# A graph network kernel: output normalised one position later on ScalarE, inverse norm kept as a column of table x, residual constants in the bias product

## Chip, cores and metric

The kernel runs on one core of a Trainium2 chip. The metric is device time in microseconds (us) of one launch. In what follows PE is TensorE (PEld its weight loads), DVE is VectorE, ACT is ScalarE, POOL is GpSimd and SP is SyncE, which here only issues DMAs. A name with q behind it (DVEq, SPq) is the sequencer of that engine.

## Reference

There are 50000 nodes with 128 features and 12500 edges. A graph convolution adds to each node's own row the rows of its sources; a node without an incoming edge has degree 1 and only its own row.

```python
def _gcn_conv(x, W, b, src, dst, dinv):
    h = x @ W
    norm = dinv[src] * dinv[dst]
    agg = jax.ops.segment_sum(h[src] * norm[:, None], dst, num_segments=x.shape[0])
    agg = agg + (dinv * dinv)[:, None] * h
    return agg + b
...
x = _gcn_conv(node_embedding, W1, b1, src, dst, dinv)     # 128 -> 256
x = _l2norm(x)                                            # x / max(|x|, 1e-12)
def f(z):
    z1 = _gcn_conv(z, Wf1, bf1, src, dst, dinv)           # 256 -> 256
    z1 = _l2norm(z1)
    return _gcn_conv(z1, Wf2, bf2, src, dst, dinv) + z    # 256 -> 256
k1 = f(x)
k2 = f(x + 0.5 * k1)
k3 = f(x + 0.5 * k2)
k4 = f(x + k3)
x = x + (k1 + 2.0 * k2 + 2.0 * k3 + k4) / 6.0
out = _gcn_conv(x, W2, b2, src, dst, dinv)                # 256 -> 128
return _layernorm(node_embedding + out)
```

## The kernel before

The kernel has four parts. A **preparation** multiplies weight matrices with each other, so that a step of the solver is one product, and builds the bias operands. For each bias a loop in VectorE (L350 to L356) writes a masked row and its high and low part into `bias_y`, `bias_r`, `bias_d` or `bias_p`; a product of `ones_of` with such an operand then adds the bias to a whole 128x512 PSUM bank. Each fp32 product is made of three fp32r products, of a high and a low part of either side (`three_products`, L125).

The **dense part** computes every node as if it had no incoming edge. It has 40 iterations of 1280 rows, five lanes of 2x128 rows each. A tile of a lane goes through steps 0 to 5: step 0 is x times W1 with a norm behind it, step 1 the product `a1w`, steps 2 to 4 the products `nw1`, `nw2`, `nw` over 256 features with a norm behind each, and step 5 gives the residual stream R, its statistics and the output Y. An iteration is written out as 30 positions k, each one step of one lane, and the order is fixed:

```python
ORDER = [((j - OFF[l]) % STEPS, l, int(j < OFF[l])) for j in range(STEPS) for l in range(LANES)]   # OFF = (0, 1, 2, 4, 5)
```

Step 0 of the five lanes stands at positions 0, 6, 12, 23 and 29, step 5 at 1, 7, 18, 24 and 25; step 0 of a lane's next tile stands five positions behind its step 5. Each engine works at its own distance from k. TensorE transposes for k+1 and multiplies for k. ScalarE rounds the transposed block of k+1 to its high part (`high_part`: XH L655 or HI L657), squares for k-1 (L672, root L676), takes the deviation for k-2 (L684) and writes Y for k-3 (`normalised`, L694). VectorE makes U for k-1 (L732, L738) or R (L746, L751), the low part for k+1 (XL L718, LO L721), variance for k-1 (var L795), the scale S for k-2 (L769), also WS (L775), and the shift for k-3 (SL L803, shift L805). GpSimd works for k-2: at step 0 it makes XS = x times S (L829) and XK = x + kb (L852), at steps 1 to 3 the normalised direction WO or WE (L842), and running sums WS (L856, L860). TensorE then transposes WO, WE or WS. SyncE issues all plain DMAs: `inputs` stores x (k), `results` stores XS, WO, WE or WS (k-3), `outputs` stores Y (k-4). The tables that these stores fill (x, sx, w1, w2, w3, ws) are read in the edge part. The load of a lane's next x stands in `results` of its step 0, behind the store of XS.

GpSimd has extra work in three kinds of iterations. In the first ten behind iteration 0 (`set_rows`) it issues 20 indirect DMAs, and at position 29 makes two wide tensors `slot_xs` (L892) and `slot_xr` (L894) and stores them. In the next ten (`get_rows`) it issues ten indirect DMAs. The rest are plain.

The **edge part** corrects the 12500 nodes of edges in 100 tiles of 128, two at a time: 50 units in each of 10 rounds. GpSimd gathers rows of a table into GA (`gather`, L1169), VectorE makes SM, one where two edges have the same target (`matrices`, L1433), and TensorE sums with it. Round 0 gathers table x, round 1 table sx, and both are 132 wide. ZT, the units' own rows, is loaded from table x in two DMAs ahead of round 0 (the first covers six units), and WB (L1451) is where a unit reads it. VectorE signals `prepared` (L1412) when its preparation and the load of seg_bc are done, and GpSimd's gathers wait for that signal. Last the corrected rows are scattered into the output.

## Time and profile before

| | |
|---|---|
| median of 3 runs | 5555.6 us (5546.24 to 5565.11) |
| profiled execution, its own time | 5565.35 us |
| its span | 5563.8 us |
| mean granted clock of TensorE | 0.893 |
| busy PE, PEld, DVE, ACT, POOL | 77%, 66%, 66%, 53%, 61% |
| moved by DMA | 683.25 MB, mean 123 GB/s |

The dense part fills the span up to about 3045 us, the edge part the rest; its first gather starts at 3056.1 us. An iteration of the dense part lasts about 82 us with `set_rows`, 71 with `get_rows` and 68 to 69 plain. The granted clock is a share of full speed, 1.0 being 2.4 GHz and 0.5 being 1.2 GHz. A time in a view counts from the start of the span; idle time in brackets is that of the engine just ahead of the row, with what ended it.

### The profile page before, as it was taken

What the parts mean: (1) busy time and instruction counts of PE and PEld (TensorE: products, weight loads), DVE (VectorE), ACT (ScalarE), POOL (GpSimd) and SP (SyncE); (2) the same over time, 40 slices, a digit from 0 to 9 for tenths busy, and PEclk for the clock granted to TensorE, in tenths of its full rate; (3) what the DMA queues carried; (4) which work ended last, traced back from release to release, by engine and by line L of the source; (5) the groups of instructions that cost most, each with busy time, mean ns of one, the idle gap of its engine ahead of it and who ended that gap; (6) DMA issues with size and microseconds to landing.
All of it is one profiled execution on the core that took longest, in us unless ns stands there. A gap on an engine that the chain in (4) does not pass through costs nothing. (4 is left out here: it accounts for less than half of the span.)

```text
span 5563.8 us, 112548 instructions
## 1 busy us (share of the span) xinstructions
PE 4288.7 (77%) x26353; PEld 3692.4 (66%) x26353; DVE 3655.8 (66%) x10835; ACT 2967.7 (53%) x10502; POOL 3403.5 (61%) x3486
## 2 busy tenths in 40 slices
PE   5777878888888888888886766668777668665877
PEld 5777777777788888788885655545655554554466
DVE  5666666676667777777774656645755774888466
ACT  2555555555656666666663753346665556333632
POOL 3777777666664455445553545557866656776677
PEclk7998898999999999999997875579999989888998
DMA  2444443233323333333332422245555656555633
GB/s 71 124 116 125 121 117 121 106 111 109 110 106 113 114 114 116 116 114 117 116 113 99 106 66 81 80 119 168 147 149 177 167 154 192 153 160 152 183 104 89
DMA packets 577674, 683.25 MB, mean 123 GB/s; under 512 B 66856, under 2 KB 439867, under 8 KB 577430
## 3 DMA queue, kind: packets, MB, share of 16 engines
q1 hardware_dynamic: 516438, 537.87, 28.7%
q0 software_dynamic: 61120, 144.14, 11.2%
q8 instruction: 35, 0.57, 0.1%
q14 instruction: 81, 0.66, 0.0%
HBM read 254.30 MB, written 428.31 MB: 123 GB/s over the span
## 5 line engine op out<-in xcount | busy, mean ns | idle before, releaser
L1245 PE MATMUL AB<-CR,M 128*128 128x256 f32 (+1 forms) x2000 | 689.3, 430 | 479.1 <-ACT CR L1324 473.5
L672 ACT ACTIVATE square<-U 128x256 f32<-128x256 f32 x1600 | 652.6, 410 | 413.7 <-DVE U L738 388.2
L842 POOL TENSOR_TENSOR WO<-U,S 128x512 f32<-128x512 f32 x400 | 416.3, 1044 | 737.8 <-DVE S L769 637.4
L1245 PEld LDWEIGHTS AB<-CR,M 128*128 128x128 f32 x2000 | 357.0, 212 | 710.2 <-ACT CR L1324 690.4
L721 DVE TENSOR_TENSOR LO<-TB,HI 128x512 fp32r<-128x512 f32 x800 | 551.2, 689 | 412.5 <-ACT HI L657 409.0
L657 ACT CAST HI<-TB 128x512 fp32r<-128x512 f32 x800 | 465.6, 582 | 668.6 <-PE TB L132 656.8
L1240 PE MATMUL AB<-GA,SM 128*128 128x256 f32 (+1 forms) x2000 | 648.0, 410 | 192.6 <-DMA GA<-table_w,src_row 88.6
L1169 POOL DMA_INDIRECT GA<-table_w,src_row x600 | 589.3, 982 | 240.1 <-issue 142.0
L125 PE MATMUL MB<-nw_hi,LO 128*128 128x256 f32 x2400 | 693.2, 289 | 0.0
L125 PE MATMUL MB<-nw_lo,HI 128*128 128x256 f32 x2400 | 692.2, 288 | 0.0
L125 PE MATMUL MB<-nw_hi,HI 128*128 128x256 f32 x2400 | 689.6, 287 | 0.0
L1451 DVE TENSOR_TENSOR WB<-AB,ZT 128x512 f32<-128x512 f32 (+1 forms) x500 | 316.8, 634 | 419.3 <-ACT CR L1324 416.9
L1240 PEld LDWEIGHTS AB<-GA,SM 128*128 128x128 f32 x2000 | 385.2, 219 | 284.4 <-issue 107.9
L1348 ACT ACTIVATE SQ<-UB,shrunk 128x256 f32<-128x256 f32 x500 | 250.0, 501 | 514.2 <-DVE UB L1520 513.9
L1324 ACT COPY CR<-AB 1x256 f32<-1x256 f32 (+1 forms) x1000 | 331.3, 331 | 344.6 <-PE AB L1245 344.6
L125 PEld LDWEIGHTS MB<-nw_lo,HI 128*128 128x128 f32 x2400 | 476.5, 199 | 30.0
L125 PEld LDWEIGHTS MB<-nw_hi,LO 128*128 128x128 f32 x2400 | 478.0, 199 | 0.0
L125 PEld LDWEIGHTS MB<-nw_hi,HI 128*128 128x128 f32 x2400 | 473.9, 197 | 0.0
L738 DVE SCALAR_TENSOR_TENSOR U<-U,MB 128x512 f32<-128x512 f32 x600 | 408.2, 682 | 91.5 <-PE MB L125 84.4
L1433 DVE TENSOR_SCALAR SM<-seg_bc,seg_col 128x128 f32 (+1 forms) x1000 | 320.2, 368 | 44.3 <-issue 31.4
L132 PE MATMUL TB<-ident,WO 128*128 128x128 f32 x1600 | 271.2, 295 | 81.0 <-POOL WO L842 77.9
L620 PE MATMUL MB<-bias_d,ones_of 128*128 128x512 f32 x600 | 298.9, 498 | 12.0 <-DVE LO L721 10.5
(295 smaller groups left out, 13178.0 us busy)
## 6 DMA issues: line engine op xcount, KB each, us to landing
table_w<-WO SPq DMA_DIRECT2D x400, 256.0 KB, 2.0
table_w<-ZT SPq DMA_DIRECT2D x300, 256.0 KB, 2.6
B<-table_w SPq DMA_DIRECT2D x300, 256.0 KB, 4.8
table_w<-WE SPq DMA_DIRECT2D x200, 256.0 KB, 2.0
table_ws<-WS SPq DMA_DIRECT2D x200, 256.0 KB, 2.0
table_x<-xt SPq DMA_DIRECT2D x200, 132.0 KB, 1.7
table_sx<-XS SPq DMA_DIRECT2D x200, 132.0 KB, 1.7
xt<-in_x_dram SPq DMA_DIRECT2D x200, 128.0 KB, 2.2
```

The costliest lines, as they stand in the source:

```text
L125: mm = nc.tensor.matmul(out_, part(b), w_[:, b, :] if blocks > 1 else w_[:, :], start=start and m == 0, stop=stop and m == len(terms) - 1, ...
L657: nc.scalar.copy(HI[l][:, :, :, :], turn(k)[:, :].rearrange("p (b g r) -> p b g r", b=KB, g=G)).then_inc(high[l], 1)
L672: sq = nc.scalar.activation(square[l][:, g, :], of, ACT.Square, scale=SHRINK_OF[s], accum_out=norm2[l][:, g:g + 1])
L721: nc.vector.tensor_tensor(LO[l][:, :, :, :], turn(k)[:, :].rearrange("p (b g r) -> p b g r", b=KB, g=G), HI[l][:, :, :, :].bitcast(fp32), ...
L738: nc.vector.scalar_tensor_tensor(out=U[l][:, :, :], in0=U1[l][:, :, :], scalar=(3.0, 7.0, 11.0)[s - 2], in1=MB[l][:, :].rearrange("p (g h) ...
L842: nc.gpsimd.tensor_tensor(to[:, :, :], of[:, :, :], S[l][:, :].unsqueeze(2).to_broadcast([P, G, H]), ALU.mult).then_inc(w_done[l], 1)
L1169: pool.indirect_dma_start(out=GA[r][:, g, 0:width(s)], out_offset=None, in_=table_, in_offset=bass.IndirectOffsetOnAxis(ap=rows_[:, u * G ...
L1240: nc.tensor.matmul(AB[v % 2][:, g, 0:w], SM[v % 2][:, g, :], GA[v][:, g, 0:w], start=True, stop=False)
L1245: nc.tensor.matmul(AB[p][:, g, 0:w], M0[p][:, g, :], CR[1 - g][:, 0:w], start=False, stop=True).then_inc(summed, 1)
L1324: nc.scalar.copy(CR[g][0:1, 0:w], AB[p][0:1, g, 0:w]).then_inc(carried, 1)
L1433: ins = nc.vector.tensor_scalar(SM[p][:, g, :], seg_bc[:, bass.ds(u * (G * P) + g * P, P)], seg_col[:, bass.ds(u * G + g, 1)], None, ALU.i ...
L1451: nc.vector.tensor_tensor(WB[r][:, :, 0:w], AB[p][:, :, 0:w], ZT[:, bass.ds(u * G, G), 0:w], ALU.add).then_inc(own_added, 1)
```

## The change

Three things change in the dense part, and the edge part follows them.

The constants kb, which GpSimd added to x as XK, go into the bias product of step 5: `bias_p` holds kb in its first half, where it held zeros, and R reads x itself. XK is gone, and the next x of a lane can be loaded only when R has read the present one, so the load is now in a function `following`, at k-2 of step 5 instead of k-3 of step 0.

The inverse norm S0 is written into column D+1 of x (`xt`), which is 132 wide. XS, its table sx and its store are gone. The store of x waits for S0 and stands at k-3 instead of k. In the edge part round 1 gathers table x again, and SM is multiplied by the column D+1 of the gathered rows; so SM waits in round 1 for its gather. For the units' own rows that column of ZT is set to 1, behind both loads of ZT, and the signal `prepared` comes after that.

`normalised` (Y) moves on ScalarE from k-3 to k-4, and the store of Y from k-4 to k-5.

```diff
-    W_OF = {"x": XW, "sx": XW, "w1": H, "w2": H, "w3": H, "ws": H}
-    tables = {name: nc.dram_tensor(f"table_{name}", (T_ROWS - (E_PAD if w < H else 0), w), fp32).ap() for name, w in W_OF.items()}
+    W_OF = {"x": XW, "w1": H, "w2": H, "w3": H, "ws": H}
+    tables = {name: nc.dram_tensor(f"table_{name}", (T_ROWS, w), fp32).ap() for name, w in W_OF.items()}
...
-        bias_p = sb("bias_p", [P, G, 2, D], fp32r, dense)
+        bias_p = sb("bias_p", [P, 2, G, D], fp32r, dense)
...
-                for n, (of, to) in enumerate(((b1_bc, bias_y), (g1_bc, bias_r), (prod[:, 2, :], bias_d), (h_bc, bias_p))):
-                    w = D if n == 3 else H
+                for n, (of, to) in enumerate(((b1_bc, bias_y), (g1_bc, bias_r), (prod[:, 2, :], bias_d), (kb_bc[:, 0, :], bias_p),
+                                               (h_bc, bias_p))):
+                    w = D if n >= 3 else H
                     for g in range(G):
-                        to_g = to[:, 1, g, :] if n == 3 else to[:, g, :]
+                        to_g = to[:, n - 3, g, :] if n >= 3 else to[:, g, :]
...
-            S0 = [sb(f"S0_{l}", [P, G], fp32, c) for l in range(LANES)]
+            S0 = [xt[:, l, :, D + 1] for l in range(LANES)]
...
-                def inputs(i, k):
...
-                    if s == 0:
-                        wait_apart(sp, x_in[l], count(n, 16, 16))
-                        store(tables["x"], n, l, xt[:, l], t0_out, 2, 0)
...
                     if s == 0:
-                        wait_apart(sp, xs_done[l], count(n, 2, 1))
-                        store(tables["sx"], n, l, XS[l][:, :, :], t0_out, 2, 1)
-                        following = (n[0], n[1] + 1) if not isinstance(n[0], int) else (n[0] + 1, 0)
-                        if not isinstance(n[0], int) or following[0] < ITERS:
-                            wait_apart(sp, t0_out[l], count(n, 32, 32))
-                            wait_apart(sp, transposed[l], count(n, 5, 1))
-                            sp.wait_ge(xs_done[l], count(n, 2, 2))
-                            sp.dma_start(xt[:, l, :, 0:D], by_row(x, following, l)).then_inc(x_in[l], 16)
+                        wait_apart(sp, s_done[l], count(n, 10, 2))
+                        store(tables["x"], n, l, xt[:, l], t0_out, 1, 0)
...
+                def following(i, k):
...
+                    if s == 5:
+                        after = (n[0], n[1] + 1) if not isinstance(n[0], int) else (n[0] + 1, 0)
+                        if not isinstance(n[0], int) or after[0] < ITERS:
+                            wait_apart(sp, t0_out[l], count(n, 16, 16))
+                            wait_apart(sp, res_done[l], count(n, 2, 1))
+                            sp.dma_start(xt[:, l, :, 0:D], by_row(x, after, l)).then_inc(x_in[l], 16)
...
                 def position(i, k):
-                    inputs(i, k)
+                    following(i, k - 2)
                     results(i, k - 3)
-                    outputs(i, k - 4)
+                    outputs(i, k - 5)
...
-                    normalised(i, k - 3)
+                    normalised(i, k - 4)
...
-                        dve.wait_ge(xs_done[l], count(n, 2, 2))
                         wait(dve, y_done[l], count(n, 1, 0))
                         for g in range(G):
                             ins = nc.vector.scalar_tensor_tensor(
                                 out=R[l][:, g, :], in0=MB[l][:, (G + g) * D:(G + g + 1) * D], scalar=S0[l][:, g:g + 1],
-                                in1=XK[l][:, g, :], op0=ALU.mult, op1=ALU.add)
+                                in1=xt[:, l, g, 0:D], op0=ALU.mult, op1=ALU.add)
...
-                    if s == 0:
-                        pool.wait_ge(s_done[l], count(n, 10, 2))
-                        wait_apart(pool, t0_out[l], count(n, 32, 0))
-                        nc.gpsimd.tensor_tensor(XS[l][:, :, :], xt[:, l], S0[l][:, :].unsqueeze(2).to_broadcast([P, G, XW]),
-                                                ALU.mult).then_inc(xs_done[l], 1)
-                    elif s < 4:
+                    if 1 <= s < 4:
...
-                    if s == 0:
-                        pool.wait_ge(x_in[l], count(n, 16, 16))
-                        wait(pool, res_done[l], count(n, 2, 0))
-                        nc.gpsimd.tensor_tensor(XK[l][:, :, :], xt[:, l, :, 0:D], kb_bc[:, :, :].to_broadcast([P, G, D]),
-                                                ALU.add).then_inc(xs_done[l], 1)
...
-            GATHERED = ("x", "sx", "w1", "w1", "w2", "w2", "w3", "w3", "ws", "ws")
-            STORED = ("sx", "w1", "w1", "w2", "w2", "w3", "w3", "ws", "ws")
+            GATHERED = ("x", "x", "w1", "w1", "w2", "w2", "w3", "w3", "ws", "ws")
+            STORED = ("x", "w1", "w1", "w2", "w2", "w3", "w3", "ws", "ws")
...
-                            first = SLOT_ROW0 + (E_PAD if s in HOP_L else 0)
+                            first = SLOT_ROW0 + (E_PAD if s % 2 == 0 else 0)
...
-                    table_ = tables[GATHERED[s]][0:SLOT_ROW0 + (2 if s in (3, 5, 7, 9) else 1) * E_PAD, :]
-                    rows_ = src_row2 if s in (3, 5, 7, 9) else src_row
+                    table_ = tables[GATHERED[s]][0:SLOT_ROW0 + (2 if s % 2 else 1) * E_PAD, :]
+                    rows_ = src_row2 if s % 2 else src_row
...
                 dve.wait_ge(prepared, 13)
                 dve.wait_ge(seg_in, 16)
-                dve.sem_inc(prepared, 1)
+                dve.wait_ge(zt_in[0], 16)
+                dve.wait_ge(zt_in[1], 16)
+                nc.vector.memset(ZT[:, :, D + 1:D + 2], 1.0).then_inc(prepared, 1)
+                dve.wait_ge(prepared, 14)
...
+                        if s == 1:
+                            rounds = s * len(range(r, UNITS, RING))
+                            dve.wait_ge(src_in[r], (u - r) * (32 // RING) + (rounds + 1) * 32)
                         for g in range(G):
-                            ins = nc.vector.tensor_scalar(SM[p][:, g, :], seg_bc[:, bass.ds(u * (G * P) + g * P, P)],
-                                                          seg_col[:, bass.ds(u * G + g, 1)], None, ALU.is_equal)
+                            seg_row, seg_of = seg_bc[:, bass.ds(u * (G * P) + g * P, P)], seg_col[:, bass.ds(u * G + g, 1)]
+                            if s == 1:
+                                ins = nc.vector.tensor_scalar(SM[p][:, g, :], seg_row, seg_of, GA[r][:, g, D + 1:D + 2],
+                                                              ALU.is_equal, ALU.mult)
+                            else:
+                                ins = nc.vector.tensor_scalar(SM[p][:, g, :], seg_row, seg_of, None, ALU.is_equal)
```

On ScalarE, at positions 4 to 6 of the dense part, the rows before are these. A name with a number is that of a lane.

```order
L672 ACTIVATE square,norm_3<-U 128x256 [waits u_done3]
L672 ACTIVATE square,norm_3<-U 128x256
L676 ACTIVATE root<-norm_3 128x2 [waits squared3]
L137 ISA [waits stats_done1]
L694 ACTIVATE Y<-R,shift,SL 128x128 [waits y_out1]
L694 ACTIVATE Y<-R,shift,SL 128x128
L655 CAST XH<-TB 128x256 [waits transposed1]
```

Now there stand:

```order
L667 ACTIVATE square,norm_3<-U 128x256 [waits u_done3]
L667 ACTIVATE square,norm_3<-U 128x256
L671 ACTIVATE root<-norm_3 128x2 [waits squared3]
L650 CAST XH<-TB 128x256 [waits transposed1]
L664 REGISTER_ALU
L667 ACTIVATE square,norm_4<-U_4 128x256 [waits u_done4]
L667 ACTIVATE square,norm_4<-U_4 128x256
L671 ACTIVATE root<-norm_4 128x2 [waits squared4]
L137 ISA [waits stats_done1]
L689 ACTIVATE Y<-R,shift,SL 128x128 [waits y_out1]
L689 ACTIVATE Y<-R,shift,SL 128x128
L652 CAST HI<-TB 128x512 [waits transposed2]
```

The two halves of Y have moved behind XH and the next lane's squares and root, to directly ahead of the next HI.

On GpSimd, the end of a `set_rows` iteration (positions 24 to 29) reads before:

```order
L842 TENSOR_TENSOR WE<-U,S 128x512 [waits u_done2,s_done2,we_out2]
L856 TENSOR_TENSOR WS<-WO,WE 128x512 [waits w_done2]
L829 TENSOR_TENSOR XS<-xt,S_3 128x264 [waits s_done3,t0_out3]
L852 TENSOR_TENSOR XK<-xt,kb_bc 128x256 [waits res_done3,x_in3]
L892 TENSOR_TENSOR slot_xs<-slot_x,dinv 128x1320 [waits slot_x_in]
L894 TENSOR_TENSOR slot_xr<-slot_x,b_bc 128x1280
```

Now there stand:

```order
L829 TENSOR_TENSOR WE<-U,S 128x512 [waits u_done2,s_done2,we_out2]
L838 TENSOR_TENSOR WS<-WO,WE 128x512 [waits w_done2]
L874 TENSOR_TENSOR slot_xs<-slot_x,dinv 128x1320 [waits slot_x_in]
L876 TENSOR_TENSOR slot_xr<-slot_x,b_bc 128x1280
L882 DMA table_x<-slot_xs 128x10x132 [waits slot_scaled]
```

XS and XK, with the wait for S of step 0, are gone from between WS and the two wide tensors.

On VectorE, at the start of the edge part, where it ends its preparation and begins round 0, the rows before are:

```order
L1398 TENSOR_SCALAR pairs<-droot 128x100
L1407 TENSOR_SCALAR shrunk<-droot 128x100 x3
L1433 TENSOR_SCALAR SM<-seg_bc,seg_col 128x128 [waits prepared,seg_in]
L1433 TENSOR_SCALAR SM<-seg_bc,seg_col 128x128 x3
L1451 TENSOR_TENSOR WB<-AB,ZT 128x2x132 [waits zt_in0,carried]
```

Now there stand:

```order
L1380 TENSOR_SCALAR pairs<-droot 128x100
L1389 TENSOR_SCALAR shrunk<-droot 128x100 x3
L1396 MEMSET ZT 128x100 [waits zt_in0,zt_in1,seg_in,prepared]
L1427 TENSOR_SCALAR SM<-seg_bc,seg_col 128x128 [waits prepared]
L1427 TENSOR_SCALAR SM<-seg_bc,seg_col 128x128 x3
```

A write to ZT has come in, which waits for both its loads, and the first SM, like GpSimd's first gather, waits for the signal behind it.

## Rows read from the trace of the kernel before

**Rows 1.** Busy time by window: three iterations (us, PE, PEld, DVE, ACT, POOL, PEclk, DMA, GB/s).

```profile
436.90:518.90 82.00, 65.23 (x451) 60.30 (x451) 54.85 (x161) 43.04 (x167) 62.61 (x62) 0.90 0.42 121
1224.30:1295.10 70.80, 61.05 (x450) 55.42 (x450) 50.03 (x161) 42.78 (x166) 45.17 (x47) 0.98 0.31 112
2696.30:2765.00 68.70, 60.65 (x451) 55.42 (x451) 50.06 (x161) 42.99 (x166) 34.75 (x35) 0.98 0.32 115
```

**Rows 2.** Order of time, a plain iteration (start us, us, engine, line, operation).

```profile
2707.49 0.87 DVE L732 SCALAR_TENSOR_TENSOR U<-MB,S,bf_bc 128x256 f32<-128x256 f32 x2
2707.66 0.88 ACT L694 ACTIVATE Y<-R,shift,SL 128x128 f32<-128x128 f32 x2 [0.78 <-DVE shift L805]
...
2708.83 0.42 DVE L718 TENSOR_TENSOR XL<-TB,XH 128x256 fp32r<-128x256 f32 x1 [0.47 <-ACT XH L655]
...
2709.31 0.80 PE L608 MATMUL MB<-bias_y,ones_of 128*128 128x512 f32 x1 [1.32 <-DVE XL L718]
```

**Rows 3.** Order of time at the start of the edge part.

```profile
3056.12 1.01 POOL L1169 DMA_INDIRECT GA<-table_x,src_row  x1 [10.59 <-DVEq L1412]
...
3083.64 0.43 DVE L1451 TENSOR_TENSOR WB<-AB,ZT 128x264 f32<-128x264 f32 x1 [0.40 <-DMA ZT<-table_x]
```

**Rows 4.** Order of time in the preparation, VectorE.

```profile
46.45 0.29 DVE L354 TENSOR_SCALAR masked<-h_bc,mask 128x128 f32<-128x128 f32 x1
...
47.35 0.29 DVE L354 TENSOR_SCALAR masked<-h_bc,mask 128x128 f32<-128x128 f32 x1
```

**Rows 5.** Order of time at position 29 of a `set_rows` iteration.

```profile
507.33 0.63 POOL L829 TENSOR_TENSOR XS<-xt,S 128x264 f32<-128x264 f32 x1 [0.49 <-DVE S L769]
...
507.91 0.74 POOL L852 TENSOR_TENSOR XK<-xt,kb_bc 128x256 f32<-128x256 f32 x1
...
509.71 1.32 DVE L795 TENSOR_SCALAR var<-mv 128x2 f32<-128x2 f32 x1
...
510.96 2.92 POOL L894 TENSOR_TENSOR slot_xr<-slot_x,b_bc 128x1280 f32<-128x1280 f32 x1
...
511.73 2.18 DVE L805 SCALAR_TENSOR_TENSOR shift<-mv,SL 128x2 f32<-128x2 f32 x1
...
515.58 0.80 PE L608 MATMUL MB<-bias_y,ones_of 128*128 128x512 f32 x1 [3.38 <-DVE XL L718]
```

**Rows 6.** Order of time in the middle of the same iteration.

```profile
463.35 0.17 DVE L769 RECIPROCAL S<-clamped 128x2 f32<-128x2 f32 x1
...
464.58 1.06 POOL L842 TENSOR_TENSOR WO<-U,S 128x512 f32<-128x512 f32 x1
...
490.03 0.78 PE L132 MATMUL TB<-ident,WE 128*128 128x128 f32 x4 [2.27 <-POOL WE L842]
```

**Rows 7.** Order of time, the next place of Y in the plain iteration.

```profile
2722.70 0.57 ACT L657 CAST HI<-TB 128x512 fp32r<-128x512 f32 x1
...
2723.30 0.69 DVE L721 TENSOR_TENSOR LO<-TB,HI 128x512 fp32r<-128x512 f32 x1
...
2724.24 0.48 PE L620 MATMUL MB<-bias_d,ones_of 128*128 128x512 f32 x1
```

**Rows 8.** Order of time at the turn of the loop.

```profile
2764.41 0.42 DVE L718 TENSOR_TENSOR XL<-TB,XH 128x256 fp32r<-128x256 f32 x1 [0.40 <-ACT XH L655]
...
2765.63 0.59 ACT L657 CAST HI<-TB 128x512 fp32r<-128x512 f32 x1 [0.21 <-issue]
```

**Rows 9.** Order of time: R, and the transposes that need the lane's next x.

```profile
2700.91 0.61 DVE L746 SCALAR_TENSOR_TENSOR R<-MB,S,XK 128x128 f32<-128x128 f32 x2 [0.67 <-PE MB L125]
...
2705.31 0.38 PE L132 MATMUL TB<-ident,xt 128*128 128x128 f32 x2
```

**Rows 10.** DMA issues (KB each, median us from issue to landing).

```profile
xt<-in_x_dram SPq DMA_DIRECT2D x200, 128.0 KB, 2.2
```

**Rows 11.** Busy time by window at the load of ZT (columns as in the first group).

```profile
3044.80:3083.60 38.80, 18.73 (x102) 15.69 (x102) 16.32 (x68) 13.61 (x50) 20.65 (x24) 0.66 1.08 294
3044.80:3056.00 11.20, 0.00 (x0) 0.00 (x0) 3.40 (x19) 0.16 (x1) 0.73 (x3) 0.50 0.95 322
```

More of the change, by code:

```diff
@@ L176, in bass_gnn_rk4_resnorm @@
             mask = sb("mask", [P, 1], fp32, c)
-            masked = sb("masked", [P, 4, G, H], fp32, c)
+            masked = sb("masked", [P, 5, G, H], fp32, c)
             dsti = sb("dsti", [ET, 3, P], i32, c)
@@ L402, in bass_gnn_rk4_resnorm @@
             xt = sb("xt", [P, LANES, G, XW], fp32, c)
-            XS = [sb(f"XS{l}", [P, G, XW], fp32, c) for l in range(LANES)]
-            XK = [sb(f"XK{l}", [P, G, D], fp32, c) for l in range(LANES)]
             XH = [sb(f"XH{l}", [P, G, P], fp32r, c) for l in range(LANES)]
@@ L457, in bass_gnn_rk4_resnorm @@
             y_done = lane_sems("y_done")
-            xs_done = lane_sems("xs_done")
             w_done = lane_sems("w_done")
@@ L521, in store @@
                     sp.dma_start(by_row(table, n, l), of).then_inc(done[l], 16)
-                def inputs(i, k):
-                    if slot(i, k) is None:
-                        return
-                    s, l, n = slot(i, k)
-                    if s == 0:
-                        wait_apart(sp, x_in[l], count(n, 16, 16))
-                        store(tables["x"], n, l, xt[:, l], t0_out, 2, 0)
                 def results(i, k):
@@ L552, in results @@
                         store(tables["ws"], n, l, WS[l][:, :, :], we_out, 2, 1)
+                def following(i, k):
+                    if slot(i, k) is None:
+                        return
+                    s, l, n = slot(i, k)
+                    if s == 5:
[4 more added lines that the diff above has]
+                            sp.dma_start(xt[:, l, :, 0:D], by_row(x, after, l)).then_inc(x_in[l], 16)
                 def outputs(i, k):
@@ L571, in _ @@
                 for l in range(LANES):
-                    sp.wait_ge(t0_out[l], 32 * ITERS)
+                    sp.wait_ge(t0_out[l], 16 * ITERS)
                     sp.wait_ge(wo_out[l], 32 * ITERS)
@@ L762, in scale @@
                     dve.wait_ge(s_done[l], count(n, 10, 2 * s + 1))
-                    if s == 0:
-                        wait(dve, xs_done[l], count(n, 2, 0))
                     if s == 1:
@@ L768, in scale @@
                         dve.wait_ge(w_done[l], count(n, 3, s - 1))
-                    nc.vector.reciprocal((S if s else S0)[l][:, :], clamped[l][:, :]).then_inc(s_done[l], 1)
+                    nc.vector.reciprocal(S[l][:, :] if s else S0[l], clamped[l][:, :]).then_inc(s_done[l], 1)
                     if s == 4:
@@ L848, in sums @@
                     s, l, n = slot(i, k)
-                    if s == 0:
-                        pool.wait_ge(x_in[l], count(n, 16, 16))
-                        wait(pool, res_done[l], count(n, 2, 0))
-                        nc.gpsimd.tensor_tensor(XK[l][:, :, :], xt[:, l, :, 0:D], kb_bc[:, :, :].to_broadcast([P, G, D]),
-                                                ALU.add).then_inc(xs_done[l], 1)
-                    elif s == 2:
+                    if s == 2:
                         pool.wait_ge(w_done[l], count(n, 3, 2))
@@ L958, in _ @@
                 for lane in (x_in, t0_out, wo_out, we_out, y_out, transposed, product, high, low, squared,
-                             root_done, s_done, u_done, res_done, stats_done, y_done, xs_done, w_done, ws_done):
+                             root_done, s_done, u_done, res_done, stats_done, y_done, w_done, ws_done):
                     for done in lane:
@@ L1590, in at @@
                         if there(4):
-                            matrices(u + 4, p)
+                            matrices(u + 4, r)
                         if s == 7 and there(-1):
```

3 lines of the change are left out of this document (2 added, 1 removed).

## Prediction

> **What bounds the kernel now.** I cut the dense part at the bias products of its loop first (the view of busy time by window) and then followed each engine in order of time through one iteration of each kind. The rows of [rows 1] hold one iteration with `set_rows` (82.0 us), one with `get_rows` (70.8) and one plain (68.7). TensorE is busy 65.2, 61.1 and 60.7 us of them: it bounds the dense part, and what can be won there is its idle time: 16.8, 9.8 and 8.0 us. There are 10, 10 and 19 iterations of these kinds. GpSimd goes from 62.6 us of work to 34.8, so it is late in the first kind only. The granted clock is 0.90, 0.98 and 0.98 there: the first kind has both levels, 1.2 and 2.4 GHz, in turn.
>
> In a plain iteration the largest idle pieces of TensorE stand before a tile's first product: [rows 2] show 1.32 us. The chain behind it is ScalarE writing Y (which waited for the shift), its copy XH behind Y, then VectorE's XL, then the product. The edge part starts with a large load of ZT, which only the seventh unit waits for [rows 3].
>
> **The change part by part.** The sum is made against the profiled execution, 5565.35 us, which is 9.75 above the median of 5555.6; I take the difference to the median unchanged.
>
> *Constants in the bias product.* The same 128x512 product runs, so TensorE pays nothing. The preparation gets six more VectorE steps in its serial chain. Three such steps take 47.35 - 46.45 = 0.90 us [rows 4], so +1.8.
>
> *XS and XK gone from GpSimd, with a store each time.* They take 0.63 and 0.74 us [rows 5], 6.9 us in the five of an iteration. Where GpSimd waits for VectorE's S next, this buys nothing; so it is in plain iterations, where GpSimd is idle half the time, and in `get_rows` ones. In a `set_rows` iteration GpSimd has work without a pause from the WO at 464.58 to the WE that TensorE waits 2.27 us for at 490.03 [rows 6]. One such pair stands just ahead of that WO, one inside the stretch. The first does not count in full: WO at 464.58 needs S, ready at 463.35 + 0.17 = 463.52, so it can come 0.9 us earlier. The second could give 1.37, but the next WO needs an S that moves with TensorE; I take 0.8. Together -1.7 of bounds 0 and -2.7.
>
> At position 29 GpSimd makes two wide tensors. VectorE's var, a 128x2 operation as is the S of [rows 6] that takes 0.17 us, was held 1.32 us until the second began at 510.96, and its shift 2.18 us until that ended at 513.88; TensorE's product came 3.38 us late [rows 5]. XS began at 507.33 after waiting 0.49 us for S, so without XS and XK the first wide tensor starts at 506.9 instead of 508.6, and the second 1.7 us earlier too. Then var meets the second tensor and is held to 512.2, but shift is no longer held; U (0.68) and XL (0.42) follow, and the product starts near 514.4 instead of 515.58: -1.2, of bounds 0 and -1.9. Of a page: the Trainium skill (GPSIMD Engine Reference, Specifications) says that GpSimd shares its memory interfaces with VectorE's two-port modes and two-input operations. By that rule the removal also speeds VectorE elsewhere; the held var agrees with it, and where VectorE has slack that is no gain.
>
> Less idle time also means less half clock. Between the first and third kind 8.8 us more idle time goes with 4.6 us more busy time [rows 1], about 0.5 us for one. For the 2.9 us won above that would be -1.5; I take half, -0.8. A `set_rows` iteration: -1.7 - 1.2 - 0.8 = -3.7.
>
> *Y one position later on ScalarE.* It helps the first product and hurts the next one. In [rows 2] XL began at 2708.83, but could not have begun before U was done at 2708.36, so at most 0.47 us of the 1.32 can be won. Y then stands before HI of the next position, where 0.88 us of ScalarE come in; there the two cancel, as L627's high part had waited little. At the next place [rows 7] there is nothing to win, since the first product did not wait. Y (0.88) moves to behind the root, directly ahead of HI at 2722.70, which goes to 2723.50; LO (0.69) ends at 2724.79 instead of 2723.99, and the product that started at 2724.24 starts near 2724.84: +0.6. At the turn of the loop [rows 8] XL had waited 0.40 for XH, which it wins, and HI at 2765.63 comes 0.5 later, which LO hands to the next product: +0.4. The two other Y of an iteration I read as nearly free, together -0.2. Sum +0.8 in a plain iteration. In the other two kinds the +0.6 falls into TensorE's wait for WE that follows: +0.2. The bound from below is -1.4 (0.47 at three places), from above +1.8 (twice 0.9).
>
> *Loads of x.* The next x of a lane used to be asked for more than twenty positions ahead; now it is asked for after R is made from it. In [rows 9] the first half of R, which reads x, ends at 2701.52 and the transpose that needs the next x starts at 2705.31. The load lands in 2.2 us [rows 10]. That leaves 1.6 us, and SP's queue ahead of it holds only stores whose sources are ready by then; the other four places have at least 1.4 us of room. Cost 0; if the cover is gone, TensorE stalls directly. The store of x waits for S0 now, in time that nobody needs.
>
> *Start of the edge part.* VectorE now waits for both loads of ZT before it sets a column, and GpSimd's first gather waits for that. The first gather was at 3056.12; the load was through at 3083.64, where WB of the seventh unit had waited 0.40 for it [rows 3]. That bounds the term from above: 27.5 us, and 0.4 for the column and the signal (two 128x2 operations on VectorE take 0.17 each [rows 6]). Without gathers beside it the load is done earlier. ZT is 128x100x132 floats, 6.76 MB, and seg_bc, loaded just ahead of it, 128x12800 of two bytes, 3.28 MB: 10.0 MB from 3044.8 on. At 322 GB/s, the rate before the first gather, they take 31.2 us and end at 3076.0; at 294, the mean up to 3083.6, 34.1 us and 3078.9 [rows 11]. With 0.4 the first gather starts 20 to 23 us later; I take +22, of bounds +20 and +28. Of a page: the Trainium skill (DMA: Bandwidth & Descriptors, Bandwidth) has 341 GB/s for transfers of a megabyte; by that the loads end near 3074, and the term would be +18.5. The rows here show less, and these I follow.
>
> *Gathers of round 1.* SM now waits for the gather of its unit, whose issue on GpSimd stands ahead of the residual that VectorE waits for anyway. Taken as 0. Without that cover 50 units would each see something like a landing (2.2 us, the nearest row [rows 10]), +110.
>
> **The sum.** Preparation +1.8; `set_rows` 10 x (-3.7 + 0.2) = -35; `get_rows` 10 x 0.2 = +2; plain 19 x 0.8 = +15; edge start +22. Together +6, which gives 5571 for the profiled execution and about **5562 us** for the median.
>
> **Rivals.**
> *A. Y later is a plain gain.* Speaks for it: the largest waits of [rows 2] stand behind Y. Against: HI is what the next product needs. Then -1.4 in all 29 later iterations (-41) instead of +17 in sum, 58 less than the forecast: 5504.
> *B. GpSimd's time is not the bound.* The time of XS and XK turns into waits for S, the half clock stays, and the edge start is left: 35 more than the forecast, 5597. For it: S at 463.52 is only 1.1 us ahead of WO. Against: the stretch of 25 us without a pause. It decides when less than half of the -3.7 arrives.
> *C. The load of x comes late.* From 1.6 us of delay on, each further us costs 2 x 38 = 76 us: 5638 at one us. Against it stand the landings, all near 2.2 us.
> *D. The edge start hides the wait.* If the first units caught up what they lost, 22 less than the forecast: 5540. Against it: nothing in round 0 waits for time, each unit for the one before.
>
> **How the numbers follow.** The three runs of before lie within 0.34%, and some 0.3% (17 us) is what a measurement can tell from no change. The forecast 0.38, A 0.26, B 0.20, C 0.05, D 0.05, and 0.06 for others of either sign. A and D are faster, with a little of the forecast's lower edge: 0.33. B and C slower with the forecast's upper edge: 0.29. Same: 0.38. The range reaches from near A to B, 5508 to 5600; the forecast's own is 5546 to 5580.
>
> **What would show it.** The first gather of the edge part starts 22 us later after the end of the dense part. A `set_rows` iteration lasts 78 to 79 us, a plain one 69 to 70; L620 behind HI has a wait for LO at the place of [rows 7]. The transposes of xt have no wait for a DMA in the loop. Wrong it is if plain iterations become shorter than 68 us, if waits for xt appear, or if the `set_rows` ones move by less than 1 or more than 7 us.

## The result, and the profile after

The changed kernel takes 5465.2 us (median of 4 runs, 5461.89 to 5468.81) against 5552.2 of the kernel before (4 runs). The ratio is 0.984, with a 95% interval of 0.9821 to 0.986: 1.6% faster, some 87 us. Forecast were 5562 us and no change to speak of, and the range ended at 5508. The prediction was wrong.

The profiled execution has a span of 5460.3 us, 103.5 less than before. Cut at the first bias product of each iteration and at the first gather, the two traces differ like this:

| part | before, us | after, us | difference | predicted |
|---|---|---|---|---|
| up to the first product of the second iteration | 110.3 | 109.6 | -0.7 | +1.8 |
| 10 iterations with `set_rows` | 818.2 | 775.6 | -42.6 | -35 |
| 10 iterations with `get_rows` | 731.5 | 689.0 | -42.5 | +2 |
| 18 plain iterations, and the rest up to the last bias product | 1307.8 | 1274.2 | -33.6 | +15 |
| last bias product to first gather | 88.3 | 110.8 | +22.5 | +22 |
| edge part | 2507.6 | 2501.0 | -6.6 | 0 |

The edge parts of the twelve kernels' profiles (before, changed and ten runs) lie between 2499.6 and 2507.6 us whatever the kernel, so the last row is no difference. The `set_rows` iterations and the edge start came in near the forecast, and the two kinds of iteration that GpSimd does not bound gained 76 us where +17 was forecast.

This is the view of busy time by window, before and then after, each of the ten `set_rows` iterations, the ten `get_rows` ones and 18 plain ones (from, to, us, PE, PEld, DVE, ACT, POOL, granted clock, DMA share, GB/s).

```profile
110.30:928.50 818.20, 651.28 (x4501) 601.71 (x4501) 547.90 (x1602) 429.45 (x1652) 626.48 (x620) 0.90 0.43 120
928.50:1660.00 731.50, 629.68 (x4501) 573.45 (x4501) 501.78 (x1601) 428.16 (x1652) 452.19 (x470) 0.95 0.31 110
1660.00:2901.40 1241.40, 1094.07 (x8100) 999.25 (x8100) 900.67 (x2880) 773.00 (x2971) 625.75 (x630) 0.98 0.32 115
```

```profile
109.60:885.20 775.60, 639.95 (x4501) 580.71 (x4501) 536.86 (x1601) 424.41 (x1653) 559.73 (x520) 0.94 0.43 118
885.20:1574.20 689.00, 608.83 (x4501) 547.33 (x4501) 498.94 (x1601) 424.27 (x1652) 382.71 (x370) 1.00 0.29 106
1574.20:2784.20 1210.00, 1084.02 (x8100) 982.13 (x8100) 897.29 (x2880) 765.43 (x2971) 508.13 (x450) 1.00 0.30 108
```

The clock went from 0.95 and 0.98 to 1.00: in `get_rows` and plain iterations TensorE now runs at 2.4 GHz nearly all the time. Before, an iteration of the same kind was short or long by it: the one of ten `get_rows` iterations and the four of 18 plain ones that ran wholly at 1.00 are the shortest of their kinds (70.61, and 67.88 to 67.92 us). The next rows, of before, show a short and a long `get_rows` iteration and a short plain one, and inside a plain iteration two stretches about the product of [rows 2].

```profile
1438.87:1513.06 74.19, 64.09 (x450) 58.56 (x451) 50.25 (x161) 42.76 (x166) 45.22 (x47) 0.93 0.30 107
1295.12:1365.73 70.61, 59.84 (x450) 54.17 (x451) 50.09 (x161) 42.84 (x166) 45.18 (x47) 1.00 0.32 112
...
2283.70:2351.57 67.87, 59.34 (x450) 54.09 (x451) 50.00 (x161) 42.94 (x166) 34.74 (x35) 1.00 0.32 117
...
2705.80:2709.20 3.40, 1.49 (x11) 1.05 (x9) 2.61 (x10) 2.59 (x12) 0.00 (x0) 0.98 0.31 107
2709.20:2712.60 3.40, 3.29 (x14) 3.10 (x15) 1.99 (x8) 2.52 (x11) 2.64 (x3) 0.51 0.55 201
```

In the first of these two TensorE is busy 1.49 of 3.40 us, with idle pieces of 0.70 and 1.32, and in the stretch behind it the clock is 0.51, the lower level of 1.2 GHz. By the clock records of the two traces the half clock lasted 7.4 us of a `get_rows` iteration and 3.4 of a plain one before, on average, and 0.2 and 0.0 after. In `set_rows` iterations it went from 16.8 to 8.7 us.

The idle pieces alone do not decide it. The short plain iteration at 2283.70 has the same two pieces, 0.72 and 1.32 us, at the same place, and its clock stays at 1.00:

```profile
2296.70 0.51 PE L608 MATMUL MB<-bias_y,ones_of 128*128 128x512 f32 x1 [1.32 <-DVE XL L718]
```

What else decides whether the half clock follows is not shown by any run here.

The same places of a plain iteration after, in order of time. It answers to [rows 2] and [rows 7].

```profile
2593.75 0.35 ACT L650 CAST XH<-TB 128x256 fp32r<-128x256 f32 x1
...
2594.44 0.88 DVE L727 SCALAR_TENSOR_TENSOR U<-MB,xt,bf_bc 128x256 f32<-128x256 f32 x2
2595.23 0.42 DVE L713 TENSOR_TENSOR XL<-TB,XH 128x256 fp32r<-128x256 f32 x1
...
2595.70 0.50 PE L603 MATMUL MB<-bias_y,ones_of 128*128 128x512 f32 x1 [0.76 <-DVE XL L713]
...
2596.39 0.86 ACT L689 ACTIVATE Y<-R,shift,SL 128x128 f32<-128x128 f32 x2
2597.17 0.56 ACT L652 CAST HI<-TB 128x512 fp32r<-128x512 f32 x1
...
2598.51 0.51 PE L622 MATMUL MB<-bias_p,ones_of 128*128 128x512 f32 x1 [0.41 <-DVE LO L716]
...
2611.18 0.50 PE L615 MATMUL MB<-bias_d,ones_of 128*128 128x512 f32 x1 [0.33 <-DVE LO L716]
```

XH no longer stands behind Y, XL follows U without a wait, and the product waits 0.76 us instead of 1.32 and takes 0.50 instead of 0.80, at the full clock. Y now holds HI back, and the products of `bias_p` and `bias_d` wait 0.41 and 0.33.

### The profile page after: what moved, and what is told of

Its sections match the earlier page's. It is cut to its first block and busy times, and to the rows that moved or that the text cites. A ratio compares the mean times of both kernels' runs of the same rounds, so it can differ in the third digit from the quotient of the medians.

```text
span 5460.3 us, 110701 instructions
## 1 busy us (share of the span) xinstructions
PE 4244.1 (78%) x26353; PEld 3626.6 (66%) x26353; DVE 3644.7 (67%) x10842; ACT 2947.8 (54%) x10502; POOL 3137.0 (57%) x3086
## 5 line engine op out<-in xcount | busy, mean ns | idle before, releaser
L125 PEld LDWEIGHTS MB<-nw_lo,HI 128*128 128x128 f32 x2400 | 464.0, 193 | 28.2
L125 PEld LDWEIGHTS MB<-nw_hi,LO 128*128 128x128 f32 x2400 | 465.9, 194 | 0.0
L829 POOL TENSOR_TENSOR WE<-U,S 128x512 f32<-128x512 f32 x200 | 208.6, 1043 | 314.8 <-DVE S L761 313.9
L132 PE MATMUL TB<-ident,WO 128*128 128x128 f32 x1600 | 259.6, 286 | 59.4 <-POOL WO L829 57.9
```

What stands on the lines that cost most here:

```text
L125: mm = nc.tensor.matmul(out_, part(b), w_[:, b, :] if blocks > 1 else w_[:, :], start=start and m == 0, stop=stop and m == len(terms) - 1, ...
L829: nc.gpsimd.tensor_tensor(to[:, :, :], of[:, :, :], S[l][:, :].unsqueeze(2).to_broadcast([P, G, H]), ALU.mult).then_inc(w_done[l], 1)
```

## Experiments

Each kernel ran in five rounds beside the kernel before. The ratios are to that kernel, with 95% intervals.

| run | median, us | ratio | interval |
|---|---|---|---|
| y_back | 5560.4 | 1.0006 | 0.9995 to 1.0017 |
| only_y | 5458.7 | 0.9826 | 0.9813 to 0.9839 |
| pool_back | 5491.4 | 0.9885 | 0.9869 to 0.99 |
| zt_free | 5448.5 | 0.9806 | 0.9793 to 0.982 |
| filler | 5530.7 | 0.9947 | 0.9934 to 0.9961 |
| filler_after | 5466.2 | 0.9831 | 0.9817 to 0.9844 |
| y_late | 5444.1 | 0.9791 | 0.9776 to 0.9806 |
| bias_first | 5418.3 | 0.9744 | 0.973 to 0.9757 |
| late_free | 5422.5 | 0.9758 | 0.9745 to 0.9772 |
| all_three | 5404.6 | 0.9724 | 0.9711 to 0.9738 |

**Which part gained: y_back and only_y.** The first is the changed kernel with Y where it was:

```diff
-                    normalised(i, k - 4)
+                    normalised(i, k - 3)
...
-                    outputs(i, k - 5)
+                    outputs(i, k - 4)
```

> The changed kernel with Y back at k-3 on ScalarE and its store back at k-4; nothing else differs. If the later Y is what took the long waits before the first product away, and with them the half clock, the get_rows and plain iterations return to those of before, 73 and 69 us: about 80 us over the changed kernel, 5540. If Y's place is worth only what the prediction gave it (a plain iteration 0.8 us shorter with it at k-3), the time falls by 15 to 5450. If the work taken from GpSimd is what gained, the time stays within 10 us of 5465.

The second is the kernel before with the opposite edit.

> The kernel before with Y at k-4 and its store at k-5 and nothing else. If Y is the cause in get_rows and plain iterations, they fall to about 69 and 67 us and the whole to about 5552 - 75 = 5477, the set_rows ones staying near 82. If GpSimd's work is the cause, there is no gain here: 5540 to 5560. The prediction's own term for it was +17: 5569.

Measured: y_back 5560.4 us, no different from before, and only_y 5458.7, 97.8 us under the 5556.5 of its rounds and a little faster than the whole change. So Y's place is the gain, and all else together is worth nothing in sum. In y_back an iteration is shorter than before by 1.0 us with `set_rows` and by 0.5 with `get_rows` and plain, some 23 us in all, and its first gather starts 18.5 us later behind the last bias product: it wins in the dense part what it pays at the start of the edge part. The windows of only_y, over the same iterations as above:

```profile
106.30:896.70 790.40, 635.55 (x4501) 577.58 (x4501) 552.06 (x1602) 425.92 (x1653) 627.88 (x620) 0.95 0.44 124
896.70:1589.80 693.10, 605.53 (x4500) 543.29 (x4500) 499.42 (x1601) 424.16 (x1651) 452.25 (x470) 1.00 0.33 116
1589.80:2801.40 1211.60, 1076.67 (x8100) 974.01 (x8100) 898.25 (x2880) 765.74 (x2972) 627.78 (x630) 1.00 0.33 117
```

GpSimd does the work of before (627.88 against 626.48 us in the first kind), and still an iteration falls by 2.8 us with `set_rows`, by 3.8 with `get_rows` and by 1.7 plain. The groups of instructions of the ten `get_rows` iterations, before and then in only_y, show what Y's place did to the bias products (line, out<-in, count | busy us, mean ns | idle us just before them, and what ended most of it).

```profile
L620 PE MATMUL MB<-bias_d,ones_of 128*128 128x512 f32 x150 | 73.2, 488 | 2.3 <-DVE LO L721 2.1
...
L627 PE MATMUL MB<-bias_p,ones_of 128*128 128x512 f32 x50 | 27.2, 545 | 5.9 <-DVE LO L721 5.4
L608 PE MATMUL MB<-bias_y,ones_of 128*128 128x512 f32 x51 | 25.8, 506 | 45.5 <-DVE XL L718 45.4
```

```profile
L620 PE MATMUL MB<-bias_d,ones_of 128*128 128x512 f32 x150 | 72.0, 480 | 6.8 <-DVE LO L721 6.5
...
L627 PE MATMUL MB<-bias_p,ones_of 128*128 128x512 f32 x50 | 24.9, 497 | 17.8 <-DVE LO L721 17.3
L608 PE MATMUL MB<-bias_y,ones_of 128*128 128x512 f32 x50 | 24.7, 494 | 18.6 <-DVE XL L718 18.6
```

A `get_rows` iteration won 2.7 us of idle time ahead of its first products and gave back 1.2 ahead of `bias_p` and 0.45 ahead of `bias_d`.

**GpSimd's part: pool_back.** The changed kernel with XS and XK made again.

```diff
+                    if s == 0:
+                        pool.wait_ge(s_done[l], count(n, 10, 2))
+                        nc.gpsimd.tensor_tensor(XS[l][:, :, :], xt[:, l], S0[l][:, :].unsqueeze(2).to_broadcast([P, G, XW]),
+                                                ALU.mult).then_inc(xs_done[l], 1)
...
+                    if s == 0:
+                        pool.wait_ge(x_in[l], count(n, 16, 16))
+                        nc.gpsimd.tensor_tensor(XK[l][:, :, :], xt[:, l, :, 0:D], b2_bc[:, :, :].to_broadcast([P, G, D]),
+                                                ALU.add).then_inc(xs_done[l], 1)
...
+                        dve.wait_ge(xs_done[l], count(n, 2, 2))
```

> The changed kernel with the two tensors XS and XK made on GpSimd again (XK with another constant), at their old places and with their old waits, read by nobody; R waits for them as before. The store of XS is not brought back. If GpSimd's time is the bound in set_rows iterations only, these return from 77.6 to about 81.5 us and the rest stays: +40, 5505. If it is also what gained in get_rows and plain iterations, +115: 5580. If the stores of XS were what cost time, no change: 5465.

Measured: 5491.4, 26 us over the changed kernel. By its windows, first `set_rows`, then `get_rows`, then plain, an iteration is longer by 1.2, 0.5 and 0.2 us.

```profile
109.20:896.40 787.20, 634.99 (x4500) 576.55 (x4500) 544.92 (x1601) 425.14 (x1652) 625.71 (x620) 0.95 0.43 116
896.40:1590.60 694.20, 606.64 (x4501) 544.17 (x4501) 497.24 (x1601) 424.14 (x1653) 451.64 (x470) 1.00 0.30 106
1590.60:2804.50 1213.90, 1076.92 (x8100) 973.68 (x8100) 893.65 (x2880) 764.99 (x2971) 626.82 (x630) 1.00 0.30 107
```

It came in between two of the expectations: the effect is largest where GpSimd is full, but only a third of the 3.7 us that I had put on it, and not zero elsewhere. The 1.2 is good to some tenths, as the same iterations last 77.6 us in the changed kernel and 77.4 in zt_free, where up to there only the slot rows' columns differ; and of the 5.2 us of the ten `get_rows` iterations 3.1 lie in the first. The stores of XS are not in this kernel, and its windows lie within 4 us of those of only_y, which has them: they cost nothing that shows.

**The clock: filler and filler_after.** To tell the half clock from the wait itself, TensorE gets work in the idle stretch without shortening the chain behind it:

```diff
-                        pe.wait_ge(low[l], count(n, 5, 1))
                         wait(pe, res_done[l], count(n, 2, 0))
+                        nc.tensor.matmul(MB[l][:, :], ones_of[0][:, :], bias_y[:, :, :].rearrange(flat), start=True, stop=True)
+                        pe.wait_ge(low[l], count(n, 5, 1))
                         nc.tensor.matmul(MB[l][:, :], ones_of[0][:, :], bias_y[:, :, :].rearrange(flat), start=True, stop=False)
```

> The kernel before, with Y at its old place, where TensorE at every step 0 issues the bias product of 128x512 once ahead of its wait for the low part and once more behind it: the first result is overwritten. The chain from Y to the product is as long as before, only the idle stretch ahead of the product holds 0.5 us of work. If a part of what Y's old place cost is half clock that follows these idle stretches of 1.3 us, get_rows iterations fall from 73.2 to about 71 and plain ones from 69.0 to about 68.2: 20 to 45 us less, 5520. If the cost is the wait alone, nothing falls, and the extra product costs up to 0.5 us at the one or two places that do not wait: 5557 to 5590.

> The changed kernel with the same doubled bias product, as a control: its get_rows and plain iterations show no half clock, so there is nothing for it to win. It costs 0.2 to 0.5 us at the places that wait less than 0.5 us: 0 to 1 us an iteration, 5465 to 5505.

Measured: filler 5530.7, 27 us under before with 200 products of 128x512 more; filler_after 5466.2, as the changed kernel. The windows of filler, in the same order:

```profile
108.30:932.00 823.70, 668.20 (x4554) 615.40 (x4552) 549.66 (x1602) 430.09 (x1654) 626.14 (x620) 0.90 0.42 119
932.00:1647.30 715.30, 621.60 (x4552) 562.50 (x4551) 500.99 (x1599) 426.86 (x1649) 451.67 (x470) 0.98 0.32 112
1647.30:2876.80 1229.50, 1098.97 (x8194) 999.66 (x8192) 901.56 (x2881) 772.21 (x2971) 624.93 (x630) 0.99 0.32 116
```

`get_rows` iterations fall by 1.6 us with the clock going from 0.95 to 0.98, plain ones by 0.7 with 0.98 to 0.99, and `set_rows` ones, where the clock stays at 0.90, rise by 0.5. The chain is as long as before:

```profile
2684.18 0.88 ACT L695 ACTIVATE Y<-R,shift,SL 128x128 f32<-128x128 f32 x2 [0.78 <-DVE shift L806]
...
2684.26 0.47 PE L607 MATMUL MB<-bias_y,ones_of 128*128 128x512 f32 x1
...
2685.83 0.61 PE L609 MATMUL MB<-bias_y,ones_of 128*128 128x512 f32 x1 [1.09 <-DVE XL L719]
```

The second product comes 1.65 us behind the start of Y, as in [rows 2] (2709.31 - 2707.66). An iteration at the full clock is no shorter than in the kernel before, 70.61 us with `get_rows` and 67.90 plain, as this one of filler:

```profile
1717.62:1785.52 67.90, 60.37 (x456) 54.82 (x456) 50.10 (x161) 42.87 (x166) 34.72 (x35) 1.00 0.32 116
```

There are only more of them: five of ten instead of one, and ten of 18 instead of four. So the gain in these two kinds is the clock's alone, and in filler_after, whose iterations of these kinds have no half clock left, the same edit gains nothing. By the Trainium skill (TensorE: Matmul & The Clock Gate, What's actually happening) the throttled state is the default and activity releases it. The traces agree in direction, with 0.51 behind a stretch that was busy 1.49 of 3.40 us, and 3.0 and 1.5 us of half clock in an iteration of filler where before has 7.4 and 3.4; the iteration at 2283.70, with such a stretch too (2293.19 to 2296.59, busy 1.47 us) and no half clock, says that this is not the whole of it.

**Where Y should stand: y_late.** The changed kernel with `normalised(i, k - 5)` for `k - 4`.

> The changed kernel with Y one position later again on ScalarE, at k-5 (its store stays at k-5 in SyncE's program). Y then stands ahead of the high part of another tile, not of the step 5 product. If it is enough that Y is not ahead of XH, the time stays within 10 us of 5465. If the waits of 0.4 to 0.5 us that now stand ahead of the product of bias_p are due to Y ahead of HI, these go and waits as long appear ahead of bias_d: no change either, but the rows move. If a wait chain longer than a us forms there, plain iterations go back to 68 and more: over 5490.

Measured: 5444.1, 21 us under the changed kernel. I had expected no change and moved waits. A plain iteration falls to 66.15 us. The groups of the 18 plain iterations, in the changed kernel and then in y_late:

```profile
L615 PE MATMUL MB<-bias_d,ones_of 128*128 128x512 f32 x270 | 127.8, 473 | 9.6 <-DVE LO L716 6.0
...
L622 PE MATMUL MB<-bias_p,ones_of 128*128 128x512 f32 x90 | 44.7, 496 | 30.5 <-DVE LO L716 29.5
L603 PE MATMUL MB<-bias_y,ones_of 128*128 128x512 f32 x90 | 44.5, 495 | 33.1 <-DVE XL L713 33.1
```

```profile
L615 PE MATMUL MB<-bias_d,ones_of 128*128 128x512 f32 x270 | 127.5, 472 | 5.3 <-DVE LO L716 3.5
...
L603 PE MATMUL MB<-bias_y,ones_of 128*128 128x512 f32 x91 | 45.0, 494 | 33.8 <-DVE XL L713 33.8
L622 PE MATMUL MB<-bias_p,ones_of 128*128 128x512 f32 x90 | 44.3, 493 | 19.6 <-DVE LO L716 18.6
```

The waits ahead of `bias_p` fall by 0.6 us an iteration, those ahead of `bias_d` by 0.2, and no other group of TensorE waits longer by as much as 0.05. So that part of them was due to Y ahead of HI, and there is a place in ScalarE's order where hardly anything waits behind Y. In `get_rows` iterations (68.79 us) little is won: the transposes of WE wait 1.25 us again at one place where the changed kernel has 0.65.

**The start of the edge part: zt_free.**

```diff
+                pool.memset(slot_xs[:, :, D + 1:XW], 1.0).then_inc(ones_set, 1)
...
-                        nc.gpsimd.tensor_tensor(slot_xs[:, :, :], slot_x[:, :, :],
+                        nc.gpsimd.tensor_tensor(slot_xs[:, :, 0:D + 1], slot_x[:, :, 0:D + 1],
...
-                dve.wait_ge(zt_in[0], 16)
-                dve.wait_ge(zt_in[1], 16)
-                nc.vector.memset(ZT[:, :, D + 1:D + 2], 1.0).then_inc(prepared, 1)
-                dve.wait_ge(prepared, 14)
+                dve.sem_inc(prepared, 1)
```

> The changed kernel without its wait for the loads of ZT: the column of ones is laid into the slot rows once, before the dense part, so VectorE needs not write ZT and signals prepared as the kernel before did. If the late first gather is a pure loss, as the prediction had it, the whole falls by 22 us to 5443. If the units catch up later, less than 8 us are won.

Measured: 5448.5, 17 us under the changed kernel. In its trace the first gather is 86.4 us behind the last bias product instead of 110.8. First the changed kernel at this place, then zt_free; they answer to the first of [rows 3].

```profile
2958.83 0.14 DVE L1396 MEMSET ZT<- 128x100 f32 x1 [29.85 <-DMA ZT<-table_x]
2959.24 1.01 POOL L1151 DMA_INDIRECT GA<-table_x,src_row  x1 [33.08 <-DVE ZT L1396]
```

```profile
2932.42 1.01 POOL L1152 DMA_INDIRECT GA<-table_x,src_row  x1 [10.31 <-DVEq L1395]
```

The 24.4 us in the trace and the 17 of the medians differ by 0.14%, about half the width of an interval.

**A better version: bias_first, late_free, all_three.** In the first, TensorE issues each bias product ahead of its wait for the low part, as here for step 5, on top of zt_free:

```diff
-                        pe.wait_ge(low[l], count(n, 5, 5))
+                        pe.wait_ge(u_done[l], count(n, 4, 4))
                         nc.tensor.matmul(MB[l][:, :], ones_of[0][:, :], bias_p[:, :, :, :].rearrange("p a g d -> p (a g d)"),
                                          start=True, stop=False)
+                        pe.wait_ge(low[l], count(n, 5, 5))
```

> The changed kernel without the wait for ZT (as in the run zt_free) and with each bias product of steps 0, 2, 3, 4 and 5 issued ahead of the wait for the low part instead of behind it, once. Waits ahead of these products (0.83, 0.76, 0.27, 0.49, 0.41, 0.33 and 0.12 us in a plain iteration) then hold the product's 0.5 us. If they are on the path, a plain iteration falls by about 2 us to 65 and the whole by 60 to 90 us under zt_free: 5370. If another chain (GpSimd's WE, VectorE) bounds it at once, it gains less than 25.

> The changed kernel with both single gains: Y at k-5 (as in y_late, 21 us) and no wait for ZT (as in zt_free, 17 us). They lie in different parts of the program, so they should add: 5465 - 38 = 5427, within 8 us. If they do not add, something in the edge part gives one of them back.

> late_free with the bias products ahead of the wait for the low part as well (as in bias_first, 30 us under zt_free). Y at k-5 and the early bias product both work on the idle stretch behind XH, HI and the low part, so here they should not add in full: Y at k-5 took 1.0 us from a plain iteration by itself, the early product 0.7. If both draw on the same wait, the time is that of the better one, 5418; if they add, 5427 - 30 = 5397. I expect 5405.

Measured: bias_first 5418.3, 30 us under zt_free and not 60 to 90. A plain iteration fell by 0.7 us and not by 2. late_free 5422.5 (expected 5427), so Y's place and the edge start add. all_three 5404.6 (expected 5405), 2.8% under before and 1.1% under the changed kernel. The groups of the 18 plain iterations of all_three say where the early products' gain stopped:

```profile
L132 PE MATMUL TB<-ident,WO 128*128 128x128 f32 x720 | 113.6, 280 | 28.9 <-POOL WO L831 28.2
...
L132 PE MATMUL TB<-ident,WE 128*128 128x128 f32 x360 | 58.4, 285 | 24.7 <-POOL WE L831 23.8
L132 PE MATMUL TB<-ident,WS 128*128 128x128 f32 x363 | 57.5, 281 | 23.3 <-DVE WS L769 23.3
L125 PE MATMUL MB<-w_hi,XL 128*128 128x256 f32 x180 | 56.3, 313 | 23.4 <-DVE XL L715 23.4
...
L125 PE MATMUL MB<-gw_hi,XL 128*128 128x128 f32 x180 | 50.0, 278 | 10.3 <-DVE LO L718 10.3
```

No bias product waits any more, but two things took the place of its wait. TensorE waits for XL and LO one product later, ahead of `w_hi`, `gw_hi` and (3.5 us) `nw_hi`: 2.1 us an iteration, where late_free has 3.2 ahead of its bias products. And the transposes wait 4.3 us an iteration for WO, WE and WS, where late_free and the changed kernel have 2.9 (in the changed kernel 20.5, 16.7 and 15.7 us of the same groups): what the early product won is waited for again in the chain over S, GpSimd and VectorE. A plain iteration goes from 66.06 us in late_free to 65.83.

## Why the prediction was wrong

*What bounds the kernel* held in part: TensorE bounds the dense part, and the chain from the shift over Y and XH to XL was the one behind the largest pieces [rows 2]. But more than its idle time could be won. In a `get_rows` iteration the idle time fell by 2.2 us and the busy time by 2.1, in a plain one by 1.2 and 0.6.

*Constants in the bias product*: +1.8 forecast; the first bias product comes 2.2 us later (56.3 against 54.1 us), near enough.

*Y one position later on ScalarE* is the step that failed, with +0.8 us for a plain iteration and +0.2 for the others where only_y has -1.7, -3.8 and -2.8. Two things were missing in it.

First, I counted the gain at places picked out by hand and balanced it place by place against HI. All five places together, as the groups show, win 2.7 us in a `get_rows` iteration ahead of the first product and lose 1.65 ahead of `bias_p` and `bias_d`; the transposes of WE wait 0.4 less as well. Between iterations at the full clock Y's place is worth 0.6 us in a plain iteration (67.9 in before, 67.3 in only_y) and 1.6 in a `get_rows` one (70.6 and 69.0). My bounds of -1.4 and +1.8 per plain iteration held this part; the value that I took between them had the wrong sign. The direction at [rows 7] was right, with 0.33 us of waiting where 0.6 was forecast, but the other places outweighed it.

Second, and larger, the half clock. I priced it only in `set_rows` iterations, as a side term of -0.8, although [rows 1] has 0.98 in a plain iteration and [rows 2] a product of 0.80 us where the same takes 0.48 in [rows 7]: the 1.32 us ahead of it was not just lost by itself, in most iterations what followed it was slowed too. The mean of before lies over its full-clock iterations by 73.15 - 70.61 = 2.5 us with `get_rows` and 68.97 - 67.9 = 1.1 us plain, and the changed kernel has lost all of it: 25 + 20 = 45 us of the 74 that these 28 iterations gained. filler shows it apart from the wait: 27 us back by keeping TensorE busy in part of the stretch. What the clock is worth in `set_rows` iterations, where it went from 0.90 to 0.94, no run sets apart. At the price of the `get_rows` ones, 2.5 us for 7.4 us of half clock, the 8.1 us less would be 2.7 of the 4.3 us that an iteration gained; this is an estimate.

*XS and XK gone*: -3.7 forecast for a `set_rows` iteration; pool_back measures -1.2, and -0.5 and -0.2 in the others, where I had put nothing. That the sum for this kind came out near (-4.3 against -3.5) is luck: Y gave most of it, -2.8 in only_y.

The term of -1.2 for position 29 measured nothing. These rows, of the changed kernel, answer to [rows 5].

```profile
486.14 2.94 POOL L876 TENSOR_TENSOR slot_xr<-slot_x,b_bc 128x1280 f32<-128x1280 f32 x1
...
486.62 2.48 DVE L787 TENSOR_SCALAR var<-mv 128x2 f32<-128x2 f32 x1
...
489.80 0.16 DVE L797 SCALAR_TENSOR_TENSOR shift<-mv,SL 128x2 f32<-128x2 f32 x1
...
491.73 0.79 PE L603 MATMUL MB<-bias_y,ones_of 128*128 128x512 f32 x1 [2.56 <-DVE XL L713]
```

As forecast, the shift is no longer held and var is held to the end of the second wide tensor (486.14 + 2.94 = 489.08). The product waits 2.56 us instead of 3.38, which looks like two thirds of the forecast. But pool_back, with XS and XK made again and Y at its new place, has the shift held as before and the same wait of the product:

```profile
496.06 2.17 DVE L801 SCALAR_TENSOR_TENSOR shift<-mv,SL 128x2 f32<-128x2 f32 x1
...
499.22 0.50 PE L606 MATMUL MB<-bias_y,ones_of 128*128 128x512 f32 x1 [2.54 <-DVE XL L716]
```

Five kernels together, at the product of this place in the same `set_rows` iteration:

| | XS and XK made | XS and XK gone |
|---|---|---|
| Y at k-3 | 3.38 us (before) | 3.34 us (y_back) |
| Y at k-4 | 2.63 us (only_y), 2.54 us (pool_back) | 2.56 us (changed kernel) |

So the 0.8 us are Y's, and to the product it is the same whether the shift is held or var. What XS and XK did cost lies at the transposes. In a `set_rows` iteration those of WO wait 2.8 us in pool_back and 1.9 in the changed kernel, the 0.9 that the first place of [rows 6] was given; those of WE, for which the second was given 0.8, wait 5.35 and 5.34. Those of WS wait 0.8 less, which nothing in the prediction names, and a part of all this goes back: TensorE is busy 0.5 us longer.

By the Trainium skill (GPSIMD Engine Reference, Specifications) the two engines share memory interfaces; the var of 2.48 us, the same operation as takes 0.17 in the median, agrees.

*Loads of x*: cost 0, and no wait of the transposes for a DMA. Right for `get_rows` and plain iterations, not for `set_rows` ones: four transposes there wait for the load, 2.8 us in all ten iterations, the longest here.

```profile
741.26 0.44 PE L132 MATMUL TB<-ident,xt 128*128 128x128 f32 x2 [1.22 <-DMA xt<-in_x_dram]
```

The load was issued at 736.25, so from issue to use 5 us pass instead of the median 2.2 from issue to landing [rows 10]. It is rival C in miniature. It comes only in iterations in which GpSimd issues 20 indirect DMAs; that these delay it is likely and not shown.

*Start of the edge part*: +22 forecast, +22.5 in the trace, and in the trace of zt_free it is gone (86.4 us, 24.4 less). *Gathers of round 1*: no cost; the two rounds together last 637.8 us against 638.9.

Of the rivals, A (Y later is a plain gain, 5504) had the sign and named the right waits; its size was too small for lack of the clock. B is half right: its time, 5597, is out, as the half clock did not stay, but the sign named for it came true, since 1.2 is less than half of the 3.7. D is out: the edge part did not catch up, 2501.0 us against the 2504.1 of zt_free with its early gather.

## What to carry to other kernels

Where the granted clock of the bounding engine is under 1.00 in some iterations of a kind and 1.00 in others, take the difference of their lengths as a price of its own: what shortens the idle pieces ahead of the slow stretches wins it as well. Do not balance a moved instruction place by place from a few windows; sum the idle time ahead of a group of instructions over a whole kind of iteration, and ask where in the order nobody waits behind it. Where two changes meet at one place, as at position 29, take each back alone before its wait is credited to one of them. A step that can be done ahead of a wait (here the bias product) should be, but count only on what the next wait leaves.

## What the runs showed of the hardware

A wait of TensorE can cost more than its length: idle pieces of 0.70 and 1.32 us were followed by a stretch at a granted clock of 0.51, and filling part of them with useless products was 27 us faster over the kernel. It need not: in iterations of the same kernel pieces of 0.72 and 1.32 us were followed by none, and so was a piece of 1.25 us in each `get_rows` iteration of y_late.

A 128x2 operation of VectorE that starts while GpSimd runs a wide two-input tensor can take until that ends: 2.48 us for var, 2.18 for the shift [rows 5]. The reciprocal SL, as small, took 0.15 us under the same tensor (at 511.54 in before).
